# Graph recommender layer: user rows fetched one by one from the SyncE queue in place of indirect transfers on GpSimd

## The diff under test

The user rows of group 0 are still fetched by POOL's indirect transfer. Those of the groups 1 to 31 are fetched by SP: it loads the 128 node numbers of a group into one partition (`nidx_row`), reads 32 of them at a time into registers, and issues one transfer of one row of 512 bytes for each, at an address taken from the register. The four parts of 32 rows are issued in the quarters 2 and 3 of a group (for the group after the next) and 0 and 1 (for the next). The ratings of a group are now loaded by 4 transfers, each for the tiles of all four quarters, in place of 16, and are issued in quarter 2 after the last one-hot matrix of the group was made. PE's transpose of the next group's user rows moves from round 8 to round 11, and the copy, the product and the join that follow it move along with it; SP counts three of its waits in registers inside the loop.

```diff
--- before.py
+++ after.py
@@ -56,12 +56,15 @@
 LAG_SUM = 17
 LOGIT_DELAY = 2 * QT
 
-R_PT, R_PCOPY, R_PW, R_PX = 8, 8, 10, 11
-R_USER0, R_USER1 = 12, 4
+R_PT, R_PCOPY, R_PW, R_PX = 11, 11, 12, 13
+R_USER0, R_USER1 = 14, 4
 R_ONEHOT = 1
 R_OUT = 1
 
 H_MAX, H_SUB, H_EXPSUM, H_NORM, H_ATTN = 4, 5, 6, 7, 0
+
+USER_ROWS = 32
+USERS = 100000
 
 FIRST = 3
 GATHER_SLOTS = 8
@@ -142,6 +145,7 @@
         onehot = sb("onehot", [P, 2, TILE], F32R)
         idx = sb("idx", [P, GQ, QT * CPT], I32)
         nidx = sb("nidx", [P, 1], I32)
+        nidx_row = sb("nidx_row", [1, P], I32)
 
         user_rows = sb("user_rows", [P, D])
         user_T = sb("user_T", [P, GT, 2, NPT])
@@ -174,8 +178,10 @@
         s_dve = sem("s_dve")
         s_gather = [sem(f"s_gather{k}") for k in range(GATHER_SLOTS)]
         s_idx = [sem(f"s_idx{k}") for k in range(GQ)]
-        s_rate = [sem(f"s_rate{k}") for k in range(GQ)]
-        s_nidx, s_user = sem("s_nidx"), sem("s_user")
+        s_rate = sem("s_rate")
+        s_nidx, s_user0 = sem("s_nidx"), sem("s_user0")
+        s_nidx_row = sem("s_nidx_row")
+        s_user = [sem(f"s_user{k + 1}") for k in range(P // USER_ROWS)]
         s_t, s_l1, s_l2 = sem("s_t"), sem("s_l1"), sem("s_l2")
         s_a1, s_a2, s_bc = sem("s_a1"), sem("s_a2"), sem("s_bc")
         s_lg = sem("s_lg")
@@ -226,12 +232,28 @@
 
         @block.sync
         def _(sp):
-            def load_quad(g, q):
+            def load_idx(g, q):
                 sp.dma_start(idx[:, q, :], edge_idx[g, q]).then_inc(s_idx[q], 16)
+
+            def load_ratings(g):
                 for quad in range(QT):
-                    sp.dma_start(rate_raw[32 * quad:32 * quad + 2 * RATINGS, q, :],
-                                 ratings[g, q, quad].partition_broadcast(2 * RATINGS)
-                                 ).then_inc(s_rate[q], 16)
+                    sp.dma_start(rate_raw[32 * quad:32 * quad + 2 * RATINGS, :, :],
+                                 ratings[g, :, quad, :].partition_broadcast(2 * RATINGS)
+                                 ).then_inc(s_rate, 16)
+
+            def load_nidx(g):
+                sp.dma_start(nidx_row[:], node_idx[g].rearrange("p a -> a p")
+                             ).then_inc(s_nidx_row, 16)
+
+            def load_users(part):
+                at = USER_ROWS * part
+                picked = nc.values_load_multi_w_load_instructions(
+                    nidx_row[0:1, at:at + USER_ROWS], [mybir.EngineType.SP], min_val=0,
+                    max_val=USERS - 1,
+                    skip_runtime_bounds_check_because="node indices name rows of the table")[1]
+                for k, user in enumerate(picked):
+                    sp.dma_start(user_rows[at + k:at + k + 1, :], user_emb[bass.ds(user, 1), :]
+                                 ).then_inc(s_user[part], 16)
 
             sp.dma_start(nidx[:], node_idx[0]).then_inc(s_nidx, 16)
             sp.dma_start(idx[:, 0, :], edge_idx[0, 0]).then_inc(s_idx[0], 16)
@@ -251,30 +273,51 @@
                 for part in range(2):
                     at = 32 * quad + RATINGS * part
                     sp.dma_start(rating_rows[at:at + RATINGS, :], rating_emb).then_inc(s_rrows, 16)
-            for quad in range(QT):
-                sp.dma_start(rate_raw[32 * quad:32 * quad + 2 * RATINGS, 0, :],
-                             ratings[0, 0, quad].partition_broadcast(2 * RATINGS)
-                             ).then_inc(s_rate[0], 16)
+            load_ratings(0)
             for q in range(1, GQ):
-                load_quad(0, q)
+                load_idx(0, q)
+            load_nidx(1)
+            sp.wait_ge(s_ut, 1)
+            sp.wait_ge(s_nidx_row, 16)
+            load_users(0)
+            load_users(1)
+
+            staged, listed, encoded = (sp.alloc_register("staged"), sp.alloc_register("listed"),
+                                       sp.alloc_register("encoded"))
+            sp.reg_mov(staged, FIRST + 2)
+            sp.reg_mov(listed, (FIRST + 2) * 16)
+            sp.reg_mov(encoded, FIRST * GQ + GQ)
+
+            def wait_counted(semaphore, counted, g, value):
+                sp.wait_ge(semaphore, value if isinstance(g, int) else counted)
 
             def group(g, _):
-                more = group_live(g, -1)
+                more = group_live(g, 0) and group_live(g, -1)
+                users_more = group_live(g, 0) and group_live(g, -2)
                 for q in range(GQ):
-                    if group_live(g, 0) and more:
-
-
+                    if more:
                         sp.wait_ge(s_t, done(g, QT * q + QT - 1, 0))
-                        load_quad(g + 1, q)
-                    if q == 2 and group_live(g, 0) and group_live(g, -2):
-                        sp.wait_ge(s_ut, g + 2)
-                        sp.dma_start(nidx[:], node_idx[g + 2]).then_inc(s_nidx, 16)
+                        load_idx(g + 1, q)
                     if q == 0 and group_live(g, 2):
                         sp.wait_ge(s_out_c, g - 1)
                         sp.dma_start(out[g - 2], out_rows[:]).then_inc(s_out, 16)
-
-            sp.wait_ge(s_ut, 1)
-            sp.dma_start(nidx[:], node_idx[1]).then_inc(s_nidx, 16)
+                    if q == 2 and more:
+                        wait_counted(s_ut, staged, g, isinstance(g, int) and g + 2)
+                        if users_more:
+                            wait_counted(s_nidx_row, listed, g, isinstance(g, int) and (g + 2) * 16)
+                        wait_counted(s_onehot, encoded, g, isinstance(g, int) and g * GQ + GQ)
+                        load_ratings(g + 1)
+                    if q >= 2 and users_more:
+                        load_users(q - 2)
+                    if q < 2 and more:
+                        load_users(q + 2)
+                    if q == 1 and users_more:
+                        load_nidx(g + 2)
+                if not isinstance(g, int):
+                    sp.reg_add(staged, staged, 1)
+                    sp.reg_add(listed, listed, 16)
+                    sp.reg_add(encoded, encoded, GQ)
+
             groups(sp, group, GT)
             sp.wait_ge(s_out, 16 * GROUPS)
 
@@ -288,9 +331,8 @@
 
 
 
-            freed, users = pool.alloc_register("freed"), pool.alloc_register("users")
+            freed = pool.alloc_register("freed")
             pool.reg_mov(freed, done(FIRST, 0, GATHER_SLOTS))
-            pool.reg_mov(users, (FIRST + 2) * 16)
 
             def wait_counted(semaphore, counted, by, g, value):
                 if isinstance(g, int):
@@ -300,7 +342,7 @@
                     pool.reg_add(counted, counted, by)
 
             pool.wait_ge(s_nidx, 16)
-            gather(user_rows[:], user_emb, nidx[:, 0:1]).then_inc(s_user, 16)
+            gather(user_rows[:], user_emb, nidx[:, 0:1]).then_inc(s_user0, 16)
 
             def group(g, rounds):
                 for r in range(rounds):
@@ -313,10 +355,6 @@
                         col = (r % QT) * CPT + c
                         gather(gathered[:, slot, c, :], item_emb,
                                idx[:, r // QT, col:col + 1]).then_inc(s_gather[slot], 16)
-                    if r == 4 and group_live(g, -1):
-
-                        wait_counted(s_nidx, users, 16, g, (g + 2) * 16)
-                        gather(user_rows[:], user_emb, nidx[:, 0:1]).then_inc(s_user, 16)
 
             groups(pool, group, 0)
 
@@ -416,7 +454,7 @@
 
             def make_onehot(g, q, more):
 
-                dve.wait_ge(s_rate[q], (g + 1) * 16 * QT)
+                dve.wait_ge(s_rate, (g + 1) * 16 * QT)
                 nc.vector.tensor_scalar(onehot[:, q % 2, :], rate_raw[:, q, :],
                                         cst[:, C_RATING:C_RATING + 1], None, ALU.is_equal
                                         ).then_inc(s_onehot, 1)
@@ -549,7 +587,11 @@
                 return last
 
             def transpose_user(g):
-                pe.wait_ge(s_user, (g + 1) * 16)
+                if isinstance(g, int) and g == 0:
+                    pe.wait_ge(s_user0, 16)
+                else:
+                    for part in s_user:
+                        pe.wait_ge(part, g * (16 * USER_ROWS))
                 nc.tensor.transpose(ps_ut, user_rows[:], ident).then_inc(s_ut, 1)
 
             def users(g):
```

## The computation

```python
e = item_emb[uv_adjacency]          # 4096 x 64 rows out of 100,000
r = rating_emb[ratings]             # 5 different rows
p = user_emb[nodes]                 # 4096 rows out of 100,000
x = relu(concatenate([e, r], -1) @ w1 + b1)
x = relu(x @ w2 + b2)
pb = broadcast_to(p[:, None, :], x.shape)
a = relu(concatenate([x, pb], -1) @ wa1 + ba1)
a = relu(a @ wa2 + ba2)
attn = softmax((a @ wa3 + ba3)[..., 0], axis=-1)
return einsum('nk,nkd->nd', attn, x)
```

## Baseline

| what | before |
|---|---|
| time, median of 3 runs (lowest to highest) | 2669.95 us (2664.54 to 2677.51) |
| span of the profiled execution | 2657.2 us |
| PE busy | 2367.4 us (89%) |
| POOL busy | 1975.1 us (74%) |
| DVE busy | 1985.5 us (75%) |
| ACT busy | 1660.7 us (62%) |
| chain that ended last, by engine | POOL 73%, issue 24%, PE 2% |
| software_dynamic queue (POOL's) | 66560 packets, 136.45 MB |
| hardware_dynamic queue (SP's) | 39952 packets, 16.40 MB |

### One profiled run, no edit

One profiled execution on the slowest core, in us unless ns is written; L12 is line 12 of the kernel. 1 busy time (PEld: TensorE's weight loads), 2 busy tenths in 40 slices (PEclk: granted clock), 3 DMA queues, 4 the chain that ended last, 5 costly groups with the idle time before them and its releaser, 6 DMA issues.

```text
span 2657.2 us, 35717 instructions
## 1 busy us (share of the span) xinstructions
PE 2367.4 (89%) x10435; PEld 1560.3 (59%) x10435; DVE 1985.5 (75%) x3357; ACT 1660.7 (62%) x2722; POOL 1975.1 (74%) x2084
## 2 busy tenths in 40 slices
PE   6899898998999999889988999898899889999897
PEld 4655555665555655556655556565566555665564
DVE  4677777777777777777777777777777777777777
ACT  4666666666666666666666666666666666666663
POOL 7777777777777777777777777777777777777772
PEclk9999999999999999999999999999999999999998
DMA  3222222222222222222222222222222222222220
GB/s 97 57 59 56 58 58 58 58 56 59 57 57 57 59 56 57 56 59 58 57 56 59 57 57 57 59 58 58 58 58 56 57 59 57 58 57 59 57 55 20
DMA packets 106543, 153.23 MB, mean 58 GB/s; under 512 B 62696, under 2 KB 67984, under 8 KB 106384
## 3 DMA queue, kind: packets, MB, share of 16 engines
q0 software_dynamic: 66560, 136.45, 20.4%
q1 hardware_dynamic: 39952, 16.40, 2.7%
HBM read 150.58 MB, written 2.10 MB: 57 GB/s over the span
## 4 chain that ended last, share of the span: by engine, by line
POOL 73%; issue 24%; PE 2%; POOLq 1%; DVE 1%; DMA 0%; ACT 0%
POOL gathered L285 72%; POOL user_rows L285 1%; POOLq L300 1%; PE ps_l L548 0%; DVE weighted L458 0%; PE ps_bc L654 0%; PE ps_a L636 0%; PE ps_a L548 0%; DMA gathered<-in_item_emb,idx 0%; POOLq L218 0%; PE ps_lg L618 0%; PE ps_t L587 0%; DVE out_T L477 0%; DMA nidx<-in_node_idx 0%; PE ps_a L638 0%
## 5 line engine op out<-in xcount | busy, mean ns | idle before, releaser
L285 POOL DMA_INDIRECT gathered<-in_item_emb,idx x2048 | 1944.5, 949 | 624.2 <-issue 624.2
L452 DVE TENSOR_TENSOR e_lo<-ps_t,e_hi 128x512 fp32r<-128x512 f32 x512 | 353.6, 691 | 403.9 <-ACT e_hi L341 402.3
L587 PE MATMUL ps_t<-cst,gathered 128*128 128x128 f32 x2048 | 330.3, 284 | 247.7 <-DMA gathered<-in_item_emb,idx 245.5
L484 DVE SCALAR_TENSOR_TENSOR a_lo<-ps_a,a_hi 128x512 fp32r<-128x512 f32 x512 | 354.2, 692 | 232.9 <-ACT a_hi L356 227.9
L636 PE MATMUL ps_a<-x,wa_f 128*128 128x512 f32 x1024 | 522.7, 592 | 0.6 <-DVE a_lo L484 0.6
L341 ACT ACTIVATE e_hi<-ps_t 128x512 fp32r<-128x512 f32 x512 | 307.0, 600 | 338.6 <-PE ps_t L587 338.4
L587 PEld LDWEIGHTS ps_t<-cst,gathered 128*128 128x128 f32 x2048 | 223.7, 141 | 429.0 <-issue 362.2
L352 ACT ACTIVATE x<-ps_l,b_col 128x512 f32<-128x512 f32 x512 | 351.6, 687 | 198.3 <-PE ps_l L548 165.9
L356 ACT ACTIVATE a_hi<-ps_a 128x512 fp32r<-128x512 f32 x512 | 306.1, 598 | 198.6 <-PE ps_a L638 197.2
L638 PE MATMUL ps_a<-ind,user_st 128*128 128x512 f32 x512 | 406.0, 793 | 0.0
L348 ACT ACTIVATE x_hi<-ps_l 128x512 fp32r<-128x512 f32 x512 | 305.2, 596 | 150.1 <-PE ps_l L548 150.1
(11 more groups left out here) (65 smaller groups left out, 2898.0 us busy)
## 6 DMA issues: line engine op xcount, KB each, us to landing
gathered<-in_item_emb,idx POOLq DMA_INDIRECT x2048, 2.5
rate_raw<-in_ratings SPq DMA_DIRECT2D x512, 20.0 KB
idx<-in_edge_idx SPq DMA_DIRECT2D x128, 8.0 KB
x<-in_node_of_edge SPq DMA_DIRECT2D x1, 2048.0 KB, 12.7
out_rows_dram<-out_rows SPq DMA_DIRECT2D x32, 64.0 KB
nidx<-in_node_idx SPq DMA_DIRECT2D x32, 0.5 KB, 2.0
user_rows<-in_user_emb,nidx POOLq DMA_INDIRECT x32, 2.5
w_f<-in_w SPq DMA_DIRECT2D x1, 128.0 KB, 2.2
```

Source lines behind the costliest of these rows:

```text
L285: return nc.gpsimd.indirect_dma_start(out=dst, out_offset=None, in_=table, in_offset=bass.IndirectOffsetOnAxis(ap=index, axis=0))
L452: nc.vector.tensor_tensor(e_lo[:, r % 2, :], ps_t[:], e_hi[:, r % 2, :], ALU.subtract).then_inc(s_e_lo, 1)
L484: nc.vector.scalar_tensor_tensor(a1_lo[:, k, :], ps_a1[:], 0.0, a1_hi[:, k, :], ALU.max, ALU.subtract).then_inc(s_a1_lo, 1)
L587: last = nc.tensor.transpose(ps_t[:, P * c:P * c + P], gathered[:, slot, c, :], ident)
```

## Forecast, written ahead of the run

POOL was taken to bound the kernel; 31 transfers of 1.25 us, 38.7 us, off 2669.95 us gave 2631 us, with SP hidden. Predicted: 2632 us, range 2622 to 2745 us.

## Measured

The kernel now needs 1.7% less time.

| what | before | after |
|---|---|---|
| time, median of 4 runs (lowest to highest) | 2670.98 us (2664.54 to 2677.51) | 2626.03 us (2623.08 to 2627.36) |
| span of the profiled execution | 2657.2 us | 2625.6 us |
| PE busy | 2367.4 us (89%) | 2364.0 us (90%) |
| POOL busy | 1975.1 us (74%) | 1952.7 us (74%) |
| chain that ended last, by engine | POOL 73%, issue 24%, PE 2% | POOL 67%, issue 23%, PE 6%, SPq 2% |

The ratio is 0.983, with a 95% interval of 0.981 to 0.985: the change takes 44.9 us off, 1.7%. The two profiled executions lie only 31.6 us apart, because that of before was quicker than all of its timed runs shown here and that of after (2627.36 us) the slowest of its four; the size of the gain is therefore read from the medians, and the traces are used for the mechanism.

What follows compares the result with a forecast made beforehand.

Steps and rivals of the forecast that it cites:

- POOL bounds the kernel: POOL's gather stream: 65 transfers a group follow each other at 1.25 us without waits, 81.3 us; other engines wait for its rows.
- The sum: Whole kernel: one POOL transfer out of each of 31 groups, 38.7 us off 2669.95 us, giving 2631 us.
- the price of a transfer: POOL's loop: a user-row transfer costs the same 1.25 us as one of item rows.
- PE has room to follow: PE's waits for gathered rows: 8 us in a group, where 1.25 are wanted.
- A row on SP costs 0.40 to 0.55 us and fits under 0.57: SP's queue: a user row, with address work and register-load share, fits its time limit, so SP stays hidden.
- limit of 0.57 us for a row: SP's refill of the one user buffer: at most 73 / 128 = 0.57 us a row.
- strongest way to the other side: SP: rows at 0.60 us make groups 84 us, PE and POOL wait, time near 2755 us; slower had chance 0.29.
- What SP's loop needs beside the rows: SP, each group: some 5 us for its other loads and 2.0 us for the last row to land.
- The rating loads come in time: SP's rating loads: issued two rounds, about 10 us, before their use, which should do.

## Afterwards

### Why the prediction was right

**POOL bounds the kernel, and its transfers are the price list: right, and shown.** The prediction held that POOL's transfers, 1.25 us from one to the next with no wait between, set the time of the kernel, and that one of user rows costs what one of item rows does. The main cause of the gain is that 31 transfers of user rows left POOL, whose indirect transfers follow each other without a wait and set the pace of everything else. With those transfers put back into the changed kernel, reading the same table into a buffer that nobody uses, the time was that of the kernel before (2663.2 us against 2662.5 us on the same chip). With those transfers alone taken out of the kernel before, it fell by 42.5 us to 2620.0 us, the time of the changed kernel on that chip (2621.1 us). The rating loads and the later transpose of the user rows, which changed too, gave nothing that these runs can tell apart from noise.

**The sum: direction and mechanism right, the term a little small.** The forecast was 31 transfers x 1.25 us = 38.7 us and 2632 us; measured were 44.9 us and 2626.03 us, with an interval of 40 to 51 us for the gain, and 41.4 us for the same kernel on another chip. The cleanest pair, the changed kernel with and without POOL's transfers on one chip, gives 2663.2 - 2621.1 = 42.1 us, 1.36 us a transfer in place of 1.25. So POOL's loop gave back more than the slot: from one group to the next it took 81.3 us in the median of the kernel before and 79.9 us with the user transfer alone taken out, 1.4 us less. The term that was mis-sized is the price of a transfer, put at its own slot and no more. In the chain of the kernel before, one transfer of item rows in a group, ten places behind that of the user rows, is itself longer (start us, us, what):

```profile
1020.28 0.94 POOL gathered L285
...
1021.53 1.09 POOL gathered L285
...
1022.92 0.94 POOL gathered L285
```

From it to the next start the median over the groups is 1.38 us, both in the kernel before and with the transfer put back; where the transfer is gone, no such place stands ten behind it. That would bring the sum to 31 x (1.25 + 0.13) = 42.8 us, close to the 42.1 us. But other places of POOL's loop are longer in other builds, and what makes one longer no run isolated; that part stays open. Fetches of instructions are not seen there: in the trace of the kernel before, no packet of the instruction queues lies between 330 and 2450 us.

**PE has room to follow: right.** The prediction counted on PE taking its rows 1.25 us a group sooner, because it stood 8 us in a group waiting for them. In 160 us PE waited for gathered rows 16.2 us before and 13.3 us after, about 1.4 us less in a group, and for hardly anything else.

**A row on SP costs 0.40 to 0.55 us and fits under 0.57: right.** The prediction estimated a row's price from other loads of SP, and its limit from the time in which the single user buffer must be filled again. A row measured 0.41 us with its address work and 0.065 us for its share of a register load, 0.48 us. What no row of the kernel before could show, the register load, came out cheap, because one load fills 32 registers in 2.07 us; for that share the range was a guess that held. SP is hidden: taking the user transfers off POOL without any row on SP gave 2620.0 us, with all 3968 rows on SP 2621.1 us.

**How near the edge: nearer than the sum said.** The forecast's limit of 0.57 us for a row leaves 128 x (0.57 - 0.48) = 12 us in a group. With 16 rows in a group issued twice, 5.1 us more of SP's work, the time did not move (2621.96 us); with 48 issued twice, 15.4 us more, it rose to 2837.7 us, 7.0 us a group, which puts the slack at 8.4 us. Those 15.4 us are 0.12 us a row, so that this run is the very case of the prediction's strongest way to the other side: a row at 0.60 us, for which it put a group at 128 x 0.60 + 7 = 84 us and the time at 2755 us. A group took 87 us with the 48 doubles, 7 us over 80. What SP's loop needs beside the rows, put at 7 us, is therefore 87 - 128 x 0.60, some 10 us. So that way, SP becoming the bound through the single user buffer, is a real mechanism of this kernel, which the change stays clear of by some 10% of a group's 80 us.

**The rating loads come in time: right.** The prediction had the ratings arrive about 10 us before their use. No engine's wait list names them, and they cost nothing visible.

The Trainium skill, DMA: Bandwidth & Descriptors, section Issuing engines are not separate DMA queues, says that transfers issued by different engines run on the same 16 DMA engines, and that issuing from several engines at the same time saves only the time of issuing. This case agrees with the second point: the DMA engines were 23% busy before and 24% after (300 to 2500 us), and what the change took off was POOL's time, 1.25 us or a little more for each transfer.

### What to carry to other kernels

When one engine's instructions follow each other at a fixed pitch with no wait between, each of them is worth its pitch, and moving even a few (here 1 in 65) to an idle queue pays in full, although the new way takes 128 instructions and 61 us of that queue in place of 1.25 us. Work out two things first: what one item costs on the new queue, and the loop through the buffer (free, issue, land, read) that must close within one period; here it closed with 8 us to spare in 80. A late first round costs little where the bounding engine may run ahead: PE's 18.2 us at the start became 1.5 us on POOL.

### What the runs showed of the hardware

- On SP's queue a load of 32 registers from SBUF took 2.07 us, 0.065 us each, and a transfer of one row of 512 bytes was issued in 0.23 us, against 0.29 us for one to 10 partitions and 0.36 us for one over 128.
- With SP made the bound by 48 more rows in a group, PE also lost its clock at each wait for user rows: the transposes that ended these waits took 0.45 us at the least and in the median, against a median of 0.27 us in the changed kernel. In the stretch from 1055 to 1057 us, right behind a wait of 12.8 us, the granted clock was 0.50, the lower of its two levels (1.2 GHz), and a matmul of 128 x 512 took 0.63 us in place of 0.39; in the ten microseconds from 1060 us on the granted clock was 1.00 again, the higher level (2.4 GHz). The mean of the execution was 0.915, against 0.991 in the changed kernel. The Trainium skill, TensorE: Matmul & The Clock Gate, section Part 1: The HAM clock gate, says that the clock is gated by how busy the PE has been lately; this trace agrees.
